# Roots, norms and transposes one pair later, and the square of relu(h) on ScalarE, in an eight-core feed-forward and pooling kernel

**Profiler page.** The page is one execution under the profiler, slowest core; times in us unless marked ns, Lnnn a source line. Parts: engine busy times, 40 slices in busy tenths (PEclk is TensorE's granted clock), DMA queues, the critical chain, the costliest instruction groups (busy, mean ns, idle before and its releaser), DMA issues.

```text
span 1146.2 us, 25359 instructions; the slowest of 8 cores (1140.8 to 1146.2 us)
## 1 busy us (share of the span) xinstructions
PE 1087.4 (95%) x8998; PEld 759.4 (66%) x8998; DVE 668.9 (58%) x1011; ACT 283.1 (25%) x524; POOL 618.7 (54%) x811
## 2 busy tenths in 40 slices
PE   5999999998998999899999999999999999999996
PEld 4344477776776777677877787778777777644442
DVE  4465398664657565544455353644485547739996
ACT  2340011333233333212121212121212121342220
POOL 3565388664646565465667564746675758201110
PEclk8999999998999999999999999999999999999998
DMA  9999734332323322132443553243422019929993
GB/s 279 325 327 287 257 46 95 103 115 79 112 83 117 116 96 99 55 102 87 164 89 48 97 160 127 79 142 128 69 75 93 6 49 227 322 75 309 322 318 130
DMA packets 59742, 166.46 MB, mean 145 GB/s; under 512 B 6882, under 2 KB 15202, under 8 KB 59106
## 3 DMA queue, kind: packets, MB, share of 16 engines
q1 hardware_dynamic: 39744, 116.93, 32.6%
q0 software_dynamic: 10224, 26.74, 9.9%
q10 hardware_dynamic: 9650, 21.15, 4.8%
HBM read 137.54 MB, written 37.75 MB: 153 GB/s over the span
## 4 chain that ended last, share of the span: by engine, by line
PE 58%; DVE 14%; DMA 11%; issue 9%; ACT 3%; POOL 2%; DVEq 1%; SPq 0%; ACTq 0%; POOLq 0%
PE PS L699 27%; PE PS L724 13%; PE PS L713 12%; DMA AB<-Wfc 5%; DMA AB<-Wproj 4%; DVE RT L1390 2%; DVE SMF L1171 2%; PE PS L893 2%; ACT RT L1031 2%; DVE CNT L1268 2%; DMA YS<-Wproj 2%; PE PS L818 1%; DVE YS L1393 1%; DVE RS L1218 1%; PE PS L757 1%
## 5 line engine op out<-in xcount | busy, mean ns | idle before, releaser
L699 PE MATMUL PS<-XNF,AB 128*128 128x256 bf16 x3584 | 429.9, 273 | 12.7 <-ACT RT L1031 12.7
L570 POOL TENSOR_TENSOR RS<-RS 128x256 bf16<-128x256 bf16 x224 | 254.4, 1136 | 310.1 <-DVE RS L1218 309.9
L699 PEld LDWEIGHTS PS<-XNF,AB 128*128 128x128 bf16 x3584 | 350.9, 98 | 105.9 <-issue 20.9
L1218 DVE TENSOR_TENSOR RS<-RT 128x512 bf16<-128x512 f32 x224 | 167.0, 746 | 310.5 <-ACT RT L1031 310.2
L724 PE MATMUL PS<-AB,RS 128*128 128x512 bf16 x896 | 267.4, 380 | 0.0
L1031 ACT ACTIVATE RT<-PS 128x512 f32<-128x512 f32 x224 | 134.0, 598 | 501.4 <-PE PS L699 451.2
L713 PE MATMUL PS<-AB,RS 128*128 128x256 bf16 x1568 | 245.0, 273 | 4.4 <-POOL RS L572 3.7
L713 PEld LDWEIGHTS PS<-AB,RS 128*128 128x128 bf16 x1568 | 143.7, 97 | 41.0 <-issue 7.2
L572 POOL TENSOR_TENSOR RS<-RS 128x256 bf16<-128x256 bf16 x224 | 163.9, 732 | 0.0
L1268 DVE SCALAR_TENSOR_TENSOR CNT<-YS,CNT 128x1024 bf16<-128x1024 f32 x120 | 153.8, 1282 | 1.4
L922 PE MATMUL PS<-AB 128*128 128x512 bf16 x512 | 114.5, 379 | 1.6 <-ACT AB L1069 1.6
(11 more groups left out here) (151 smaller groups left out, 779.6 us busy)
## 6 DMA issues: line engine op xcount, KB each, us to landing
AB<-Wfc SPq DMA_DIRECT2D x32, 512.0 KB, 11.5
AB<-x SPq DMA_DIRECT2D x32, 512.0 KB, 11.3
out<-AB POOLq DMA_DIRECT2D x31, 512.0 KB, 8.3
X<-x SPq DMA_DIRECT2D x28, 512.0 KB, 3.8
AB<-Wproj SPq DMA_DIRECT2D x26, 512.0 KB, 11.7
XTP<-xtm_scratch SPq DMA_DIRECT2D x44, 256.0 KB, 3.4
XTP<-xn_scratch SPq DMA_DIRECT2D x18, 512.0 KB, 3.9
AB<-xn_scratch SPq DMA_DIRECT2D x16, 512.0 KB, 16.4
```

Source lines behind the costliest of these rows:

```text
L570: po.tensor_tensor(g[:, 128:384], h[:, 0:256], h[:, 256:512], ALU.add).then_inc(sem["cmb"], 1)
L699: ins = pe.matmul(hbk(("h", n))[:, half * 256:(half + 1) * 256], fc_cols(2 * (n % 16) + half, c), xnf(b)[:, c * 256:(c + 1) * 256], start= ...
L1218: ve.tensor_mul(hr(n), RB, RB).then_inc(sem["sq"], 1)
```

**Timings so far.**

| quantity | value |
| --- | --- |
| time, median of 3 runs | 1149.99 us |
| profiled execution, its own time | 1147.8 us |
| span in that profile, slowest core | 1146.2 us |
| TensorE (PE) busy | 1087.4 us, 95% |
| VectorE (DVE) busy | 668.9 us, 58% |
| GpSimd (POOL) busy | 618.7 us, 54% |
| ScalarE (ACT) busy | 283.1 us, 25% |
| loop of 224 pairs, from the chain of waits | about 142 to 982 us of the span |
| TensorE idle ahead of L922 (last stage), over the span | 1.6 us, ended by ACT L1069 |

**Reference program.**

```python
xn = layernorm(x)                                  # x: (8, 4096, 1024) f32, no affine part
# attention-like branch, h = 16 heads of 64
mixed_q = xn @ Wq + bq;  mixed_k = xn @ Wk + bk
q_w = softmax((mixed_q @ Wqa + bqa) / 8, over the sequence)
pooled_q = sum over s of q_w * mixed_q             # one vector for each batch entry
mixed_qk = mixed_k * pooled_q
k_w = softmax((mixed_qk @ Wka + bka) / 8, over the sequence)
pooled_k = sum over s of k_w * mixed_qk
s = (pooled_k * mixed_q) @ Wt + bt + mixed_q
# feed-forward branch
hid = square(relu(xn @ W_fc.T))                    # 4096 hidden units
y = hid @ W_proj.T
g = silu(mean of 5 spikes of a leaky integrator driven by y)   # a count of thresholds that y exceeds
out = x + s * g
```

**Patch.** The square moves from VectorE to ScalarE: ScalarE writes relu(h) into RB and then squares RB into `hr(n)` right behind it. The schedule tables move: statistics begin one pair later (`prep` begins at 14), the root comes one pair after its statistics instead of in the same pair, the norms two pairs after instead of one, the transposes and scores follow one pair later against `prep`, and the softmax and k-score stretches shift with them. The spikes of the first four row tiles are spread over pairs 2 to 13. The first half of the last stage is issued after the 13th M unit instead of after the 16th.

```diff
--- before.py
+++ after.py
@@ -56,12 +56,12 @@
 
 
 def prep(m):
-    return 13 + 6 * (m - 4)
-
-
-SQ = prep(15) + 14
+    return 14 + 6 * (m - 4)
+
+
+SQ = prep(15) + 17
 WK = SQ + 31
-KS0 = WK + 9
+KS0 = WK + 10
 SK = KS0 + 18
 END_K = SK + 30
 LAST = NP - 16
@@ -75,10 +75,10 @@
 SIDE[15] = ("score", "q", 3)
 for _m in range(4, NB):
     for _c in range(4):
-        SIDE[prep(_m) + 3 + _c] = ("tr", _m, _c)
-    SIDE[prep(_m) + 8] = ("score", "q", _m)
-SIDE[prep(15) + 10] = ("score", "q", 0)
-SIDE[prep(15) + 12] = ("score", "q", 1)
+        SIDE[prep(_m) + 4 + _c] = ("tr", _m, _c)
+    SIDE[prep(_m) + 9] = ("score", "q", _m)
+SIDE[prep(15) + 11] = ("score", "q", 0)
+SIDE[prep(15) + 13] = ("score", "q", 1)
 for _p, _s in (("q", SQ), ("k", SK)):
     SIDE[_s + 1] = ("mt", _p, 0)
     SIDE[_s + 2] = ("spread", _p, 0)
@@ -87,10 +87,10 @@
         SIDE[_s + 5 + _i] = ("pool", _p, _i)
     for _i, _n in enumerate((24, 25, 26, 29)):
         SIDE[_s + _n] = ("proj", _p, _i)
-for _i, _n in enumerate((2, 3, 4, 6)):
+for _i, _n in enumerate((3, 4, 5, 7)):
     SIDE[WK + _n] = ("wq", "k", _i)
-SIDE[WK + 7] = ("row", "k", 0)
-SIDE[WK + 8] = ("bias", "k", 0)
+SIDE[WK + 8] = ("row", "k", 0)
+SIDE[WK + 9] = ("bias", "k", 0)
 for _m in range(NB):
     SIDE[KS0 + _m] = ("score", "k", _m)
 
@@ -127,10 +127,11 @@
     return ("mfin", 9 * (n // 16 + 1)) if p == 15 else ("ymm", NJ + 15 * (n // 16) + p + 1)
 
 
-SPIKE1_AT = {n: (2 * (n - 3), 2 * (n - 3) + 1) for n in range(3, 13)}
-CNT1_AT = {6: 0, 8: 1, 11: 2, 13: 3}
+SPIKE1_AT = {2: (0,), 3: (1, 2), 4: (3,), 5: (4, 5), 6: (6,), 7: (7, 8), 8: (9,), 9: (10, 11), 10: (12, 13),
+             11: (14, 15), 12: (16, 17), 13: (18, 19)}
+CNT1_AT = {6: 0, 9: 1, 12: 2, 14: 3}
 STATS_AT = {prep(m) + t: 2 * m + t for m in range(4, NB) for t in range(2)}
-NORM_AT = {prep(m) + 1 + t: 2 * m + t for m in range(4, NB) for t in range(2)}
+NORM_AT = {prep(m) + 2 + t: 2 * m + t for m in range(4, NB) for t in range(2)}
 SCALE_AT = {n + i: ((eb, 2 * i), (eb, 2 * i + 1)) for eb, n in enumerate((END_K + 2, END_K + 7, LAST + 6, LAST + 11))
             for i in range(4)}
 WT_LOAD_AT = {END_K: 0, END_K + 6: 1, END_K + 11: 2, LAST + 10: 3}
@@ -461,12 +462,12 @@
                     sp.dma_start(xnf(b + 1), xn_d[b + 1]).then_inc(sem[f"lf{(b + 1) % 2}"], 16)
                 if n + 3 in STATS_AT:
                     load_x(STATS_AT[n + 3])
-                if n == prep(15) + 8:
+                if n == prep(15) + 9:
                     sp.wait_ge(sem["hb"], HBN["tr", 15, 3] + 1)
                     sp.wait_ge(sem["st_xt"], 16 * (NB - 4))
                     sp.wait_ge(sem["st_f0"], 16)
                     sp.dma_start(XT, xn_d[0]).then_inc(sem["lk0"], 16)
-                if n == prep(15) + 9:
+                if n == prep(15) + 10:
                     sp.wait_ge(sem["hb"], HBN["score", "q", 15] + 1)
                     sp.wait_ge(sem["st_xn"], 16 * (NB - 4))
                     sp.wait_ge(sem["st_f1"], 16)
@@ -906,8 +907,11 @@
             def final(k):
                 t, nh = k // 2, k % 2
                 if k == 0:
+                    pe.wait_ge(sem["mev"], CH)
+                    pe.wait_ge(*named(evac_of(HBN["h", NP - 1])))
+                    pe.wait_ge(sem["ya"], 6 * NB2)
+                if k == 1:
                     pe.wait_ge(sem["mev"], NU)
-                    pe.wait_ge(sem["cbev"], 2)
                 if k == 2:
                     pe.wait_ge(sem["crow"], 1)
                 if k >= 4:
@@ -975,7 +979,9 @@
                 if u == 8:
                     bias_row()
                 m_unit(u)
-            for k in range(2 * NT):
+                if u == 12:
+                    final(0)
+            for k in range(1, 2 * NT):
                 final(k)
 
         def act_prog(ac):
@@ -1029,6 +1035,14 @@
                 if n >= 1:
                     ac.wait_ge(sem["sq"], n)
                 ac.activation(RB, hbk(("h", n)), AF.Relu).then_inc(sem["ha"], 1)
+
+            def square(n):
+                if n >= 4:
+                    ac.wait_ge(*named(y_done(n - 4)))
+                else:
+                    ac.wait_ge(sem["ymm"], NJ)
+                ac.wait_ge(*named(evac_of(HBN["h", n])))
+                ac.activation(hr(n), RB, AF.Square).then_inc(sem["sq"], 1)
 
             def acc_copy(b):
                 ac.wait_ge(sem["spk"], 10 * b)
@@ -1124,6 +1138,7 @@
             for n in range(NP):
                 b, p = 2 + n // 16, n % 16
                 relu(n)
+                square(n)
                 for kind, m, cp in sides(n):
                     if kind == "tr":
                         tr_out(m, cp)
@@ -1133,8 +1148,8 @@
                             xn_store(m)
                 if p == 0 and n > 0:
                     acc_copy(b - 1)
-                if n in STATS_AT:
-                    rstd(STATS_AT[n])
+                if n - 1 in STATS_AT:
+                    rstd(STATS_AT[n - 1])
                 if n in CNT1_AT:
                     k = CNT1_AT[n]
                     cnt_store(FIRST_ORDER[k], 5 * (k + 1))
@@ -1208,14 +1223,6 @@
                 ve.wait_ge(sem["fold"], 4 * p + 1)
                 ve.tensor_tensor(wblk(p, 1), wblk(p, 1), wblk(p, 3), ALU.subtract).then_inc(sem["fold"], 1)
                 ve.tensor_tensor(wblk(p, 2), wblk(p, 2), wblk(p, 0), ALU.subtract).then_inc(sem["fold"], 1)
-
-            def square(n):
-                if n >= 4:
-                    ve.wait_ge(*named(y_done(n - 4)))
-                else:
-                    ve.wait_ge(sem["ymm"], NJ)
-                ve.wait_ge(*named(evac_of(HBN["h", n])))
-                ve.tensor_mul(hr(n), RB, RB).then_inc(sem["sq"], 1)
 
             def acc_add(b, i):
                 y11, y12, y21, y22 = (YS[:, o:o + 256] for o in (0, 256, 1024, 1280))
@@ -1446,7 +1453,6 @@
             first_y_evac()
             for n in range(NP):
                 b, p = 2 + n // 16, n % 16
-                square(n)
                 for key in sides(n):
                     side_out(key)
                 if b > 2 and p == 0:
```

**Predicted.** TensorE was taken to bound the loop, with about 30 us exposed where blocks are prepared. Sum: 1150 - 25 (loop) - 1 (last stage) = 1124 us, range 1114 to 1138.

**After the run.** Change in run time: -2.5%.

The changed kernel takes 1122.2 us (median), the kernel before 1150.1 us beside it: a ratio of 0.9753, with a 95% interval of 0.9731 to 0.9775. The time was forecast at 1124 us. One of the four executions of each kernel was slow (1314.2 us after, with the cores of one die at a granted clock of about 0.81, and 1188.0 us before), and the ratios leave such executions out.

The account below looks back on a forecast made before the run.

Parts of the forecast that it names:

- The place of the gain: Loop where blocks are prepared: about 30 us exposed, 25 us TensorE idle in four stretches plus some 5 us of clock.
- the first of its two ties: ScalarE takes the root in the statistics' pair, stands 3.54 us; the next relu is late, TensorE waits 0.85 us.
- The second tie: In the loop, the relu waits for the square of the pair before, on VectorE behind spikes and norms; no separate size.
- The forecast of 25 us: Loop: 80 to 90% of the 30 us exposed comes back, about 25 us, since block boundaries keep their accumulator copies.
- None of the saved VectorE time is on the path: VectorE loses 224 squares of 746 ns, 167 us; the gain comes from removed waits, not from this time.
- some 5 us of two stretches at a lower granted clock: Two of four 100 us stretches with block preparation had granted clock 0.97 and 0.98, counted among the 30 us exposed.
- The last stage: Its earlier first half can give at most about 1 us of the 1.6 us idle there.
- The strongest way to the slow side: Square reloads function tables around 24 roots, about 60 us more ScalarE time, ending near 1180 us; slower by over 2%: 0.04.

**Why the prediction was right, and where a step of it was wrong.**

**The place of the gain was right.** The prediction said that TensorE is exposed only where blocks are prepared, about 30 us, and that some 25 us of them would come back. The kernel went from 1150.1 to 1122.2 us, and the loop of 224 pairs gave 25.4 us of that on the median core (844.3 to 818.9 us). Counted pair by pair in the two traces, from one beginning of h to the next, 22.2 of 25.7 us (the mean of the eight cores) lie in pairs 13 to 91, in which the later blocks are prepared.

**The main cause is ScalarE standing at the root for statistics that VectorE has not yet taken.** Before, it did so 24 times in the loop, 67.4 us in all and up to 4.0 us at a time; the next relu in its list came late, and TensorE waited for the PSUM bank. These are the waits of the kernel before in the loop:

```profile
ACT SMF L984 <- DVE SMF L1173: 67.4, 24, 4.0
ACT RT L1031 <- DVE RS L1218: 27.9, 15, 3.2
...
PE PS L699 <- ACT RT L1031: 12.7, 15, 1.9
PE PS L757 <- DVE XTP L1185: 11.6, 8, 4.5
```

And these of the kernel after:

```profile
PE PS L758 <- DVE XTP L1200: 4.1, 2, 2.0
ACT SMF L990 <- DVE SMF L1188: 4.1, 2, 2.0
```

Taking the root one pair later, as the only change to the kernel before, brought it from 1147.9 to 1132.4 us (ratio 0.9872, 0.9854 to 0.9889) and TensorE's idle time behind the relu from 12.7 to 2.1 us. In the kernel that has all of the change but leaves the square on VectorE, putting the root back into the pair of its statistics made the loop 15.4 us longer (823.0 to 838.4 us). The prediction named this wait, with its 3.54 us, as the first of its two ties; that step held.

**The second tie cost little.** The prediction also said that the relu is held up by the square of the pair before, on VectorE behind spikes and norms, and that cutting this tie pays. This is the step that failed. With everything changed except the square, left on VectorE, the relu still waited 29.8 us for the square, in 16 waits (27.9 us in 15 before), and TensorE waited 1.2 us for the relu; the kernel took 1126.7 us, and its loop was 4.1 us longer than that of the full change. With the square on ScalarE and an empty step of VectorE put into the chain at the old place of the square, for which the relu waited 6.7 us in all, the kernel lost nothing: ratio 0.9731 (0.9712 to 0.9750) beside 0.9753 (0.9731 to 0.9775). Both were measured with the root already later. Moving the square pays in another way: the statistics are ready when the root asks for them. With the square moved and no table changed, the wait at the root fell from 67.4 to 11.7 us and the kernel took 1127.0 us. Whether VectorE is earlier there because it has less to do, or because it no longer waits for the relu, was not separated. In the one stall of 3.54 us at the root, the trace of the kernel before shows some of both, as VectorE stood 1.32 us for the relu and then squared for 0.69 us ahead of those statistics:

```profile
409.06 0.69 DVE L1218 TENSOR_TENSOR RS<-RT 128x512 bf16<-128x512 f32 x1 [1.32 <-ACT RT L1031]
```

**So the two halves of the change overlap.** Before, the loop took 844.3 us. Moving the square alone took it to 823.9 us, moving the tables alone to 823.0 us, both together to 818.9 us: 20.4 us and 21.3 us, but 25.4 us together. The forecast of 25 us did not need to know this; whoever had added up the two halves would have forecast over 40 us.

**"None of the saved VectorE time is on the path" was nearly right for the new tables.** Giving VectorE an idle multiply of 989 ns in each pair of the changed kernel, more than the square ever cost (746 ns), made the loop 3.2 us longer (818.9 to 822.1 us; 1124.9 us in all). With the old places of root and norms it was not tried. GpSimd's work stretched with the multiply, from 605 to 680 us. The Trainium skill says in "SBUF — State Buffer", section "SBUF: two separate sides", that VectorE instructions with two SBUF inputs and GpSimd instructions that read SBUF exclude each other on a shared pair of ports; the 75 us agree with that. The old square, also with two SBUF inputs, stood in the chain ahead of GpSimd's work on the same pair, and GpSimd was busy 619 us with it.

**The clock gave back less than was counted.** The prediction counted some 5 us of two stretches at a lower granted clock among the 30 us that were to come back for the most part. Windows of 20 us, before and then after (the third figure from the right is the clock):

```profile
260.00:280.00 20.00, 15.51 (x125) 11.46 (x124) 10.39 (x20) 6.52 (x16) 7.55 (x12) 0.83 0.26 80
460.00:480.00 20.00, 15.51 (x122) 11.69 (x121) 10.44 (x18) 6.20 (x13) 8.71 (x12) 0.91 0.07 27
```

```profile
200.00:220.00 20.00, 17.85 (x138) 13.76 (x139) 12.14 (x19) 9.06 (x19) 11.57 (x15) 0.91 0.22 81
380.00:400.00 20.00, 17.80 (x137) 13.44 (x138) 12.74 (x19) 9.57 (x19) 9.76 (x14) 0.91 0.25 81
```

On this core there are still two dips, elsewhere: 0.17 and 0.09 of 20 us, 5.2 us, have become twice 0.09, 3.6 us. Only 1.6 us came back. Of the other cores, which had two dips each before, one has none after, three have one and three have two. Over the loop of the profiled core the idle time of TensorE that has a named engine or transfer behind it fell from 30.1 to 8.6 us, 21.5 us. With the clock that makes 23.1 us, while the loop became 25.4 us shorter; no row names the rest. A stall may cost more than its row says: the pair whose relu came late lasted 4.79 us, against 3.78 us for the matching pair after, a loss of 1.01 us where the row shows 0.85 us of idle time. With 1.6 us from the clock, 25.4 - 1.6 = 23.8 us came from the idle time, of some 25 us that the prediction counted there: more than the 80 to 90% that it expected back. One miss made up for the other, so that the sum of 25 us held was in part luck.

**The last stage was sized well enough.** The earlier first half was to give at most 1 us. The idle time before the stage fell from 1.6 to 0.8 us, and the part behind the loop from 159.5 to 159.2 us on the median core.

**The strongest way to the slow side did not happen.** The prediction's rival was that the square needs another function table than the root, and that reloads in the loop add about 60 us. ScalarE loads a function table once ahead of the loop and once ahead of the last stage's gates (1283 ns each), as before: the square needs no table of its own beside logarithm and exponential. The Trainium skill says in "ScalarE: Activation LUTs", section "Table sets: the hidden batching unit", that functions come in named sets, that the cheap ones (it lists relu, copy, identity and abs) are filled into every set, and that one set holds both logarithm and exponential; the trace agrees for relu and copy, and shows the same for the square.

**What to carry to other kernels.**

An engine that is busy 25% of the time can still set the pace: look in its list for an instruction that waits for a late producer, and for what stands behind it. Here it was put behind the next link of the critical chain, the root behind the next relu, a change of two lines that gave more than half of the gain (15.5 of 27.9 us). Before two changes are added up, ask whether they remove the same wait.

**What the runs showed that was not expected.**

In the changed kernel, an extra wait made the loop shorter, not longer. With an empty step of VectorE for each pair, which keeps VectorE from running ahead of ScalarE, the loop of the median core took 813.8 us beside 818.9 us; GpSimd's busy time was 577 us beside 605 us, and TensorE's waits for GpSimd (2.2 us after the change) did not occur in that trace. They did not occur either with an idle multiply of VectorE in each pair, with GpSimd busy 680 us, so GpSimd's busy time does not explain them. A free VectorE may do its spikes in bunches that slow GpSimd; this was not tested. The intervals of the two whole times, as ratios, overlap (0.9712 to 0.9750 and 0.9731 to 0.9775), so only the loop in the profiled execution shows it.

A short stall can cost twice. In the kernel after, these rows of TensorE stand in a row:

```profile
382.94 0.59 PE L725 MATMUL PS<-AB,RS 128*128 128x512 bf16 x2
385.57 0.38 PE L758 MATMUL PS<-I,XTP 128*128 128x128 bf16 x4 [2.04 <-DVE XTP L1200]
385.79 0.69 PE L714 MATMUL PS<-AB,RS 128*128 128x256 bf16 x4
386.32 0.81 PE L725 MATMUL PS<-AB,RS 128*128 128x512 bf16 x2
386.92 3.41 PE L700 MATMUL PS<-XNF,AB 128*128 128x256 bf16 x16
390.16 0.49 PE L714 MATMUL PS<-AB,RS 128*128 128x256 bf16 x3
```

After an idle time of 2.04 us the sixteen matmuls of h are shown with 3.41 us, where they are shown with 1.91 us otherwise: the granted clock had fallen from the full 2.4 GHz to the level of 1.2 GHz for a while (a share of 0.50 from 386.6 to 390 us). On this core, both dips that are left in the loop stand behind such a wait for the norms. The wait does not always bring a dip: core 0 has the same two idle times of 2.04 us, and its clock stayed at 1.00 in both stretches.
